# Group-mean matrix made on GpSimd, early issue of four x loads, warm-up matmuls moved, last output in halves

### Which function is being tuned?

```python
xn = layernorm(x, eps=1e-5)                      # x: (8, 2048, 4096) f32, over the last axis
bm = mask.reshape(128, 32, 128, 32).sum(axis=(1, 3)) > 0      # 32x32 blocks that are on
attn = xn @ (weight * blocks(bm)).T + bias       # 4096 x 4096
ffn = xn @ W.T + b                               # 4096 x 4096
q, k = xn @ Wq.T, xn @ Wk.T                      # 8 heads of 32
w = softmax((q * k).sum(-1) / sqrt(32))          # over the 8 heads
h = xn @ A.T                                     # 8 heads of rank 16
ffn += einsum(w, h, Bm)                          # low-rank part
out = x + attn + ffn
```

### What does the change do?

GpSimd writes qm with a memset and four selects, behind its first weight load; the load of qm is gone. SyncE issues x pieces 0 to 3 in the first block, ahead of its barrier. The warm-up matmuls before two later pieces (eight each) are gone, and 40 are put between the joins of tile 0 and tile 1. The last output is computed, evacuated and stored in two halves of 256 columns. Other edits (a split of `turn`, more cases in `on_pool` and `on_act`) leave the order of the work as it was with the tables as they are.

```diff
-WARM_BEFORE = {(0, 7): 12, (3, 0): 12, (4, 7): 8, (6, 4): 8}
+WARM_BEFORE = {(0, 7): 12, (3, 0): 12}
+WARM_BEHIND_JOIN = {0: 40}
...
-            sync.sem_clear(range(S["c_qm"].num, S["g_app"].num + 1))
+            sync.sem_clear(range(S["g_qm"].num, S["g_app"].num + 1))
+            for s in range(4):
+                sync.dma_start(stage(("x", s)), xs_d[s]).then_inc(S["st%d" % SLOT["x", s]], 16)
...
-                for s in range(4 * ti, 4 * ti + 4):
+                for s in range(max(4, 4 * ti), 4 * ti + 4):
...
+            def group_means():
+
+                qm = qm_sb.ap().rearrange("p (a c) -> p a c", c=32)
+                g.memset(qm_sb.ap(), 0.0).then_inc(S["g_qm"], 1)
+                for k in range(4):
+                    g.wait_ge(S["g_qm"], k + 1)
+                    g.affine_select(qm, qm, [[0, 4], [-1, 32]], ALU.not_equal, 0.25,
+                                    base=-32 * k, channel_multiplier=1).then_inc(S["g_qm"], 1)
+
             for i in range(8):
                 if i == 1:
+                    group_means()
                     squares(0)
                 if i == QK_SPLIT:
...
-            a.dma_start(qm_sb.ap(), qm_d).then_inc(S["c_qm"], 16)
...
-            a.wait_ge(S["c_qm"], 16)
+            a.wait_ge(S["g_qm"], 5)
             a.activation(sd_t, qm_sb.ap()[:, 0:4], AF.Sqrt, bias=0.0, scale=1.0)\
                 .then_inc(S["a_sq"], 1)
...
-            for j in range(NOUT):
+            for j in range(NOUT - 1):
                 a.wait_ge(S["v_ev"], j + 1)
                 a.dma_start(out_d[j], xres(j)).then_inc(S["ot%d" % (j % NXR)], 16)
                 if 1 <= j and j - 1 + NXR < NOUT:
                     a.wait_ge(S["ot%d" % ((j - 1) % NXR)], 16 * ((j - 1) // NXR + 1))
                     res_load(j - 1 + NXR)
+            for half in range(2):
+                cols = slice(256 * half, 256 * half + 256)
+                a.wait_ge(S["v_ev"], NOUT + half)
+                a.dma_start(out_d[NOUT - 1][:, cols], xres(NOUT - 1)[:, cols])\
+                    .then_inc(S["ot%d" % ((NOUT - 1) % NXR)], 16)
             for b in range(NXR):
-                a.wait_ge(S["ot%d" % b], 16 * len(range(b, NOUT, NXR)))
+                extra = 16 if b == (NOUT - 1) % NXR else 0
+                a.wait_ge(S["ot%d" % b], 16 * len(range(b, NOUT, NXR)) + extra)
 
         @blk.vector
...
+            def evac_last(half):
+                j, at = NOUT - 1, 256 * half
+                v.wait_ge(S["p_acc"], NOUT + half)
+                v.wait_ge(S["xr%d" % (j % NXR)], 16 * (j // NXR + 1))
+                v.scalar_tensor_tensor(xres(j)[:, at:at + 256],
+                                       bank((NOUT + half) % 7)[:, 0:256],
+                                       bias_of(j // 4), xres(j)[:, at:at + 256],
+                                       op0=ALU.add, op1=ALU.add).then_inc(S["v_ev"], 1)
...
-            for j in range(NOUT):
+            for j in range(NOUT - 1):
                 evac(j)
                 while u < mixed_by(j):
                     mix(u)
                     u += 1
+            evac_last(0)
+            evac_last(1)
...
+            def last_output(half):
+
+                g, ti = 3, 12 + 2 * half
+                at_bank = bank((NOUT + half) % 7)[:, 0:256]
+                t.wait_ge(S["v_ev"], NOUT + half - 7)
+                for u in range(NU - 4, NU):
+                    for b in range(8):
+                        at = (u % RING) * 1024 + b * 128
+                        t.matmul(at_bank.rearrange("p (t k) -> p t k", t=2),
+                                 WR.ap()[:, at:at + 128],
+                                 xn[:, ti:ti + 2, 8 * (u % 4) + b, :],
+                                 start=(u % 4 == 0 and b == 0), stop=False)
+                t.matmul(at_bank, bmt_c(7)[:, 384:512],
+                         WH.ap()[:, g * 512 + half * 256:g * 512 + half * 256 + 256],
+                         start=False, stop=True).then_inc(S["p_acc"], 1)
+
...
-            t.wait_ge(S["c_qm"], 16)
+            t.wait_ge(S["g_qm"], 5)
             n_h = 0
             for ti, first, end in STAIR + [(i, 0, 8) for i in range(4, NT)]:
                 for piece in range(first, end):
                     warm(WARM_BEFORE.get((ti, piece), 0))
                     for r in JOINED_BEFORE.get((ti, piece), ()):
                         join_stats(r)
+                        warm(WARM_BEHIND_JOIN.get(r, 0))
                     gen(ti, piece)
...
+            last_output(0)
+            last_output(1)
```

More of the change, by code:

```diff
@@ L58, in on_pool @@
 def on_pool(ti):
-    return (0, 2) if ON_POOL[ti] == 2 else (0, 2, 3)
+    return {2: (0, 2), 3: (0, 2, 3), 4: (0, 1, 2, 3)}[ON_POOL[ti]]
 def on_act(ti):
-    return (1, 3) if ON_POOL[ti] == 2 else (1,)
+    return {2: (1, 3), 3: (1,), 4: ()}[ON_POOL[ti]]
 def stats_done(ti):
@@ L181, in build_nc @@
     idb_d = nc.dram_tensor("idb", [128, 128], BF16, kind="ExternalInput").ap()
-    qm_d = nc.dram_tensor("qm", [128, 128], F32, kind="ExternalInput").ap()
     out_d = nc.dram_tensor("out", [NOUT, 128, 512], F32, kind="ExternalOutput").ap()
@@ L298, in build_nc @@
     for name in (
-        ["c_qm", "c_ld"] + ["st%d" % i for i in range(NSTG + NXS + NLENT)]
+        ["g_qm", "c_ld"] + ["st%d" % i for i in range(NSTG + NXS + NLENT)]
         + ["qw%d" % i for i in range(8)] + ["hw%d" % i for i in range(2)]
@@ L517, in moments @@
                 for k in range(first, 4):
+                    if r and TURN_FIRST[r] == 2 and k == 3:
+                        turn(r - 1, 0)
                     s = 4 * r + k
@@ L540, in factors, with turn @@
                                        op0=ALU.mult, op1=ALU.mult).then_inc(S["v_rs"], 1)
-            def turn(r):
-                for s in in_own_tile(r):
-                    v.wait_ge(S[applied(s)[0]], applied(s)[1])
[L546 to L552, removed]
+            def turn(r, half):
+                if half == 0:
+                    for s in in_own_tile(r):
+                        v.wait_ge(S[applied(s)[0]], applied(s)[1])
+                for s in (4 * r + 2 * half, 4 * r + 2 * half + 1):
+                    v.wait_ge(S[applied(s)[0]], applied(s)[1])
+                words = xb_words(half).rearrange("p (b i) -> p b i", i=32)
+                for b in (0, 16):
+                    v.transpose(xn_words[:, r, b:b + 16, half * 32:(half + 1) * 32],
+                                words[:, b:b + 16, :]).then_inc(S["v_x"], 1)
             def scores(ti):
@@ L636, in _ @@
             for r in range(NT):
-                if r and TURN_FIRST[r]:
-                    turn(r - 1)
+                if r and TURN_FIRST[r] in (1, 3):
+                    turn(r - 1, 0)
+                if r and TURN_FIRST[r] == 1:
+                    turn(r - 1, 1)
                 moments(r)
-                if r and not TURN_FIRST[r]:
-                    turn(r - 1)
+                if r and TURN_FIRST[r] == 0:
+                    turn(r - 1, 0)
+                if r and TURN_FIRST[r] != 1:
+                    turn(r - 1, 1)
                 for ti in range(len(V_STEP)):
@@ L651, in _ @@
             mask_w(0)
-            turn(NT - 1)
+            turn(NT - 1, 0)
+            turn(NT - 1, 1)
             scores(11)
@@ L819, in _ @@
             blocks(1)
-            for j in range(4, NOUT):
+            for j in range(4, NOUT - 1):
                 if j in (4, 5):
@@ L868 @@
     idb = np.eye(128).astype(ml_dtypes.bfloat16)
-    qm = np.where(p[:, None] % 32 == p[None, :] % 32, 0.25, 0.0).astype(np.float32)
     nc = build_nc()
     shared = dict(mask=mask_l, wa=weights(w), wf=weights(W), wqk=wqk_l, wh=wh_l, BmT=BmT_l,
-                  bias=bias_l, bd=bd, idb=idb, qm=qm)
+                  bias=bias_l, bd=bd, idb=idb)
     in_maps = []
```

### Where does the old version spend its time?

How to read it: one execution, slowest core, us unless ns; L and a number is a source line. 1 busy time by engine, 2 the same in 40 slices (tenths; PEclk the granted TensorE clock), 3 DMA queues, 4 the chain that set the end, 5 groups by cost and what they waited for, 6 DMA issues and landing times.

```text
span 1113.7 us, 14708 instructions; the slowest of 8 cores (1111.0 to 1113.7 us)
## 1 busy us (share of the span) xinstructions
PE 1068.4 (96%) x4968; PEld 486.8 (44%) x4968; DVE 665.1 (60%) x796; ACT 102.2 (9%) x177; POOL 94.2 (8%) x114
## 2 busy tenths in 40 slices
PE   0779999999999999999999999999999999999998
PEld 0334444444444444444444444444444444444443
DVE  3488778776666666666666666666555555444111
ACT  4467642000000000000000000000000000000000
POOL 2246671000000000000000000000000000000000
PEclk9999999999999999999999999999999999999999
DMA  8999966989999999999999999999999898664210
GB/s 247 217 332 286 332 217 230 296 291 327 332 316 318 331 327 315 319 315 326 317 327 325 320 324 321 323 310 325 324 299 285 287 309 283 221 215 172 76 38 38
DMA packets 104618, 309.43 MB, mean 278 GB/s; under 512 B 12000, under 2 KB 13152, under 8 KB 104544
## 3 DMA queue, kind: packets, MB, share of 16 engines
q1 hardware_dynamic: 64944, 235.01, 65.8%
q10 hardware_dynamic: 37008, 67.19, 18.0%
q0 software_dynamic: 2592, 6.29, 3.6%
HBM read 281.18 MB, written 33.55 MB: 283 GB/s over the span
## 4 chain that ended last, share of the span: by engine, by line
PE 86%; DMA 7%; issue 2%; POOL 1%; ACT 1%; DVE 1%; SPq 1%; DVEq 0%; ACTq 0%; POOLq 0%
PE PS L766 79%; DMA STG<-xs 4%; PE PS L780 2%; PE PS L714 2%; PE PS L732 2%; DMA WR<-wqk 2%; DMA XN<-xs 1%; POOL R L370 1%; SPq L324 1%; ACT R L444 0%; ACT WH L430 0%; DVE SMALL L524 0%; POOL XN L378 0%; DVE XN L551 0%; POOL WR L348 0%
## 5 line engine op out<-in xcount | busy, mean ns | idle before, releaser
L766 PE MATMUL PS<-XN,WR 128*128 128x512 bf16 x4096 | 904.8, 379 | 0.0
L766 PEld LDWEIGHTS PS<-XN,WR 128*128 128x128 bf16 x4096 | 400.7, 98 | 481.2
L592 DVE TENSOR_TENSOR STG<-STG,BME 128x1024 f32<-128x1024 f32 x127 | 155.2, 1222 | 83.9 <-DMA STG<-wa 83.1
L608 DVE TENSOR_TENSOR WR<-STG 128x1024 bf16<-128x1024 f32 x126 | 154.4, 1225 | 74.8 <-DMA STG<-wf 63.6
L576 DVE TENSOR_REDUCE MS<-STG 128x32 bf16<-128x1024 int32 (+1 forms) x122 | 146.2, 1201 | 24.0 <-DMA STG<-mask 21.6
L714 PE MATMUL PS<-WR,XN 128*128 128x512 bf16 x512 | 121.0, 393 | 4.6 <-DMA WR<-wqk 2.4
L625 DVE SCALAR_TENSOR_TENSOR R<-PS,BIAS,R 128x512 f32<-128x512 f32 x70 | 52.3, 747 | 106.5 <-PE PS L780 106.5
L625 DVE SCALAR_TENSOR_TENSOR XR<-PS,BIAS,XR 128x512 f32<-128x512 f32 x58 | 43.3, 747 | 89.4 <-PE PS L780 89.4
L714 PEld LDWEIGHTS PS<-WR,XN 128*128 128x128 bf16 x512 | 51.3, 103 | 66.5 <-issue 14.2
L385 POOL DMA_DIRECT2D R<-BmT x8 | 4.3, 538 | 708.2 <-PE PS L780 677.6
L780 PE MATMUL PS<-WH,R 128*128 128x512 bf16 x128 | 48.0, 379 | 0.0
(11 more groups left out here) (66 smaller groups left out, 222.1 us busy)
## 6 DMA issues: line engine op xcount, KB each, us to landing
STG<-wa SPq DMA_DIRECT2D x127, 512.0 KB, 8.8
STG<-wf SPq DMA_DIRECT2D x126, 512.0 KB, 10.5
STG<-mask SPq DMA_DIRECT2D x122, 512.0 KB, 10.9
R<-xr ACTq DMA_DIRECT2D x70, 256.0 KB, 8.6
out<-R ACTq DMA_DIRECT2D x70, 256.0 KB, 7.6
XN<-xs SPq DMA_DIRECT2D x32, 512.0 KB, 18.6
XR<-xr ACTq DMA_DIRECT2D x58, 256.0 KB, 8.4
out<-XR ACTq DMA_DIRECT2D x58, 256.0 KB, 7.6
```

What stands on the lines that cost most here:

```text
L592: v.tensor_tensor(w4, w4, bass.AP(blk_on.tensor, blk_on.offset, [list(blk_on.ap[0]), [1, 32], [0, 32]]), op=ALU.mult).then_inc(S["v_mul"], 1)
L608: v.tensor_tensor(WR.ap()[:, (u % RING) * 1024:(u % RING + 1) * 1024], stage(("w", u)), stage(("W", u)), op=ALU.add)\
L766: mm = t.matmul(out_bank(j).rearrange("p (t k) -> p t k", t=4), WR.ap()[:, at:at + 128], xn[:, 4 * g:4 * g + 4, 8 * v + b, :], start=(v == ...
```

### How fast was the old version?

| what | before |
|---|---|
| time, median of 3 runs | 1117.24 us (1117.06 to 1118.68) |
| time of the profiled execution | 1115.23 us |
| span of its slowest core | 1113.7 us (the others from 1111.0 us) |
| TensorE matmuls busy | 1068.4 us, 96% |
| VectorE busy | 665.1 us, 60% |
| ScalarE, GpSimd busy | 102.2 us, 94.2 us |
| mean of the DMA traffic | 278 GB/s |

### Faster or slower?

Slower: a run takes 1.5% more time than it did.

| what | before | after |
|---|---|---|
| time, median of 6 runs | 1119.3 us (1117.06 to 1121.53) | 1137.03 us (1135.27 to 1140.64) |
| ratio | | 1.0149, 95% interval 1.0132 to 1.0166 |
| time of the profiled execution | 1115.23 us | 1138.08 us |
| span of its slowest core | 1113.7 us | 1136.5 us |
| TensorE matmuls busy | 1068.4 us | 1100.9 us |

The kernel is 1.5% slower. A ratio in this document compares executions in which no core's clock was cut, except this first one: here each of the eight executions of the changed kernel in which the clocks were read (the six of the table and two more) had at least one pair of cores at a cut clock, that is, with the granted clock of TensorE at 0.81 of full speed for a long stretch.

The account below looks back on a forecast made before the run. TensorE, never idle from about 164 us, and before that the statistics of x, which follow the loads, were taken to bound the kernel; 0.7 + 0.5 = 1.2 us off 1117.24 gave 1116.1 us, range 1114.0 to 1117.8.

Parts of the forecast that it names:

- strongest way to the other side: The joins have slack, so 1.8 us of removed matmuls is kept too: 1114.3 us; chance of faster by over 0.2% 0.33.
- The removed small matmuls: Sixteen before two later x pieces, about 1.8 us in all; the join at 163.32 us takes nearly all of it back.
- The 40 small matmuls: Between the first two joins: 5.2 us inside a 10.07 us wait; projections behind may run faster but wait for weights: 0.
- The earlier start: First x load issued before the first block's barrier, 0.5 us earlier, full queue about 0.2 us shorter: -0.7 us, to last join.
- The end: Last output in halves: addition saves about 0.4 us, store perhaps 0.2 us, doubled instructions cost 0.1 us: -0.5 us.

### Why was the prediction wrong?

**The forecast.** 1116.1 us was predicted, within 0.2% of before, with 0.10 for slower; measured were 1137.03 us against 1119.3 us, a ratio of 1.0149.

**The main cause.** TensorE's granted clock fell to 0.81, between its levels of 1.2 GHz (0.50) and 2.4 GHz (1.00), in pairs of cores for about 160 us, most of it in the projection phase. In the profiled execution cores 0 to 3 had it and spanned 1133.8 to 1136.5 us; cores 4 to 7 ran the same program in 1111.4 to 1117.3 us. 36 matmuls took 9.61 us at 0.81 and 7.93 us at 1.00; 160 us at 0.81 lose 30 us, and 5 us of waits vanish. All eight executions of the changed kernel whose clocks were read in this measurement had it in at least one pair; the six of the kernel before took 1117.06 to 1121.53 us, and a cut pair spans 1130 us and more, so none of them had it. Run again later beside the kernel before, the changed kernel took 1116.06 and 1117.57 us in the two executions without the cut, beside 1115.22 us of before, and 1134.32 and 1330.16 us in the two with it.

**The step that failed** is one that the prediction did not take: it priced small matmuls by their own length and by what waits for them, and took the full clock of TensorE as given, a term at nothing without a reason. The cut cost some 22 to 25 us in the profiled execution, against 1.2 us forecast to be gained. The clock's row of the profile before stood at 9 in every slice, which told nothing of the margin. The prediction's strongest way to the other side was a faster kernel, so the state that decided had no place in the sum. The kernel before has the cut as well, in 12 of 63 executions on the chips of the experiments; the changed kernel had it in 8 of 8 and then 2 of 4.

**How much of that is the change** is shown in part only. The 40 matmuls alone, added to the kernel before: 3 of 11 executions with the cut, and a ratio of 1.0002 in the others. The sixteen alone removed: 4 of 11, and 0.9992. The whole change with the sixteen put back: 4 of 10, and 0.9998; with only the first eight of them put back: 3 of 10, and 1.0004. The whole change with the matrix loaded again: 7 of 11, where the kernel before beside it had 1 of 13. All kernels with the 40 in and the sixteen out together: 17 of 23. So the change goes with a higher frequency of the cut, no single part was found that does it, and making the matrix on GpSimd isn't needed for it. The whole change without the 40 had it in 4 of 4 on one chip; with the early loads undone too it had 1 of 10, and with the matrix loaded instead 0 of 10, both on another chip, so the chip can't be told from the parts. That the first result had no exception, and the second had two in four, may be the chip, the time or chance. One thing the traces do exclude: in cores 2 and 3 of the profiled execution the cut began at 64 us, while the removed sixteen stood at 83 and 95 us (in core 0 of the kernel before), so there it was not their gap that set it off.

**How the cut came and went.** It took pairs of cores: in an execution of 1135.75 us cores 4 and 5 had mean clocks of 0.994 and 0.992, and cores 6 and 7 of the same die 0.968 and 0.967. It ended after about 160 us with TensorE at 100% busy, and eight cores of the kernel before, 96% busy in its profile, ran without it in 51 of 63 executions. The Trainium skill, page "TensorE: Matmul & The Clock Gate", section "Part 1: The HAM clock gate (the "warmup" mystery)", tells of a limit on peak current that takes a die to 13/16 of the clock once three of its cores run dense matmuls, and holds it while the load lasts. By the number, 0.81, the trace agrees; by the scope and the time it does not. The measurement decides.

**The removed small matmuls were to be taken back by the later joins.** This held, and their removal can cost more than that. In the changed kernel's core 7 the joins waited at 98.87, 123.75, 153.57 and 164.59 us, 0.86 + 0.92 + 0.68 + 2.01 = 4.5 us, where the same core of before waited 0.79 and 1.46 us. Alone, the removal gave a ratio of 0.9992 with an interval that holds 1. But a longer wait before the last join can be followed by a lower clock, which the prediction did not price. In core 4, behind a wait of 2.49 us, the clock was 0.63 from 166 to 170 us, and the stretch from this join to the first transposes took 206.58 - 165.72 = 40.9 us, where core 7 needed 203.76 - 164.59 = 39.2 us: 1.7 us lost in the longest of the cores without the cut.

**The 40 small matmuls were priced at 0, and might speed up the projections behind them.** They fit into the wait, at 6.68 us where 5.2 us was estimated. The speed-up did not come: behind them TensorE idled for 6.76 us, and the first eight projections took 3.57 us as before. The price may be above 0. The four kernels with the 40 that have a ratio stand at 0.9998 to 1.0010, the three without them at 0.9984 to 0.9992. On one chip, without the cut, the changed kernel with eight of the sixteen put back stood at 1.0004 (0.9990 to 1.0018), and the one without the 40, with the matrix loaded, at 0.9984 (0.9974 to 0.9995). These two differ in more than the 40, and the cause wasn't shown.

**The earlier start was priced at 0.7 us, carried to the last join.** The start came, the carrying did not. The first issue went from 1.52 to 1.29 us, 0.2 us where 0.5 us was estimated, the first statistics of core 0 from 8.82 to 7.75 us, and its first join from 19.39 to 14.60 us, with the matrix ready at 6.9 us. The second join came at 28.46 us for 30.02 us, and the third at 48.09 us for 48.11 us: nothing was left, long before the cut. On the mean of the eight cores these three joins went from 17.9, 29.4 and 47.4 us to 16.2, 29.1 and 47.5 us. In between, the projections of core 0 waited 1.46 + 2.44 = 3.90 us for their weights, where they had waited 0.89 + 1.56 = 2.45 us, and the 36 behind the waits took 10.87 us for 9.95 us. GpSimd now issues its first weight load at 4.00 us and no longer at 2.02 us, as the four early issues stand ahead of the first block's barrier and end at 3.10 us. Whether this made the weights late was not tested.

**The end was priced at 0.5 us.** This held: the last addition took 0.48 us for 0.75 us, and the two halves of the matmuls 3.66 us each for 7.07 us. From the first transposes on TensorE (at 199.80 us before, at 201.57 us after) core 5 needed 1111.0 - 199.80 = 911.2 us before and 1112.3 - 201.57 = 910.7 us after, and the other cores without the cut show the same two values.

**The sum without the 40 and without the cut** came out near the forecast, in part by luck. With the 40 left out and the matrix loaded, no execution of ten was cut, and the kernel took 1113.99 us, a ratio of 0.9984: 1.8 us less than before, where 1.2 us was forecast for the whole change. But with the 40 left out, the matrix made on GpSimd and the early issue of x undone, it took 1114.26 us, a ratio of 0.9987, on the same chip. So the early issue, which carried 0.7 us of the sum, was not needed for it.

### What carries over to other kernels?

A full clock in the profile before is no promise for a kernel that changes when its matmuls and its pauses fall: ask for the clock of every core and for the share of executions in which a pair is cut, and put that risk into the range. Where some cores of an execution are 20 us longer than others at the same program, read the windows' clock before any wait. Small matmuls that are to keep TensorE warm gave nothing here, with a wait of 6.76 us behind them. Removing small matmuls ahead of joins that wait gave nothing measurable either. And a head start is worth only what is left of it at the next wait for something else: here 4.8 us at the first join were gone at the third.

### What did the runs show of the hardware?

The cut came and went for two neighbouring cores together: cores 0 and 1 from 86 to 87 us of their spans to 247 us, cores 2 and 3 from 64 to 224 us. With the 40 small matmuls left out it came in cores 0 and 1 at 88 us and ended 159 us later. In other executions the mean clock was much lower: one of the changed kernel took 1330.16 us, with cores 0 to 3 at a mean of 0.814 to 0.817 while cores 4 to 7 stood at 0.993 to 0.995, so there it lasted nearly the whole span. An execution with the cut had it in one to three pairs of the four. Waits of 2.49 and 2.60 us before the last join were followed by a stretch at 0.50, in which eight matmuls took 3.34 and 2.90 us in place of 1.89 us.
